# Attention with scores in 32-row tiles, computed twice, the second time turned

## What was changed

Scores take four PSUM banks, made one tensor, in place of two, and work is done in units of four batches, so that a bank holds one tile of 32 rows (four heads) for the four batches of a unit. Queries and keys each get two copies in which every other 8 (or 16) features are zero, written by ScalarE from PSUM; no DMA places keys. Scores are computed twice, as matmuls of 32 rows: first with queries on PSUM's partitions, from which VectorE takes the maximum; the maxima are split in three bf16 parts and transposed by one matmul; then with keys on the partitions, where further matmuls take the maxima off in PSUM. ScalarE's exponential reads that PSUM and writes the probabilities as the head matmuls need them. The head matmuls and the sums over keys are both taken by TensorE in 32-column tiles, and the reciprocals are spread over rows by further matmuls. A turn (`turn`) does half a unit of the first kind and half an earlier unit of the second. The mask goes through DRAM into two layouts. The first layer norm of groups 1 to 7 moves from GpSimd to ScalarE, contexts are loaded two groups ahead, and the groups are unrolled without a loop. The experts' part is the same, with other tiles for two buffers. The core of the diff (left margin cut by four):

```diff
--- before
+++ after
+    score = stack.enter_context(nc.psum_tensor("score", [P, 4, 512], F32))
+    bank = [score[:, i, :] for i in range(4)] + [stack.enter_context(nc.psum_tensor(f"bank{i}", [P, 512], F32))[:, :] for i in range(4, 8)]
+    o_bank, r_bank, misc_a, misc_b = bank[4:8]
...
+    UNIT = 4
+    LAST_UNIT = 2 * GROUPS - 1
+    FRONT, BACK = (0, 1), (2, 3)
+    LEAD = 4
+    TURNS = 4 * (GROUPS - 1)
...
+        load_ctx(0)
...
+        load_ctx(1)
...
+        sp.wait_ge(s["masked_split"], 1)
+        sp.dma_start(mask_split.rearrange("s (b k) -> b s k", k=S), mask_p[:, :, :]).then_inc(s["mask_stored"], 16)
+        sp.wait_ge(s["mask_stored"], 16)
+        for i in range(4):
+            sp.dma_start(mask_rows[32 * i:32 * i + 3, :, :].rearrange("s b k -> s (b k)"), mask_split).then_inc(s["mask_placed"], 16)
+        by_unit = mask_split.rearrange("s (u b k) -> s b u k", b=UNIT, k=S)
+        for i in range(4):
+            for part in range(3):
+                r = 32 * i + UNIT * part
+                for a in range(2):
+                    sp.dma_start(mask_cols[r:r + UNIT, :, a, :], by_unit[part]).then_inc(s["maskT_placed"], 16)
...
+        sp.wait_ge(s["zeros_made"], 1)
+        for c in range(2 * N // (8 * P)):
+            if c < GROUPS - 2:
+                sp.wait_ge(s["cT_done"], c + 1)
+                load_ctx(c + 2)
...
-        def spread(n, k):
-            wait_later(pool, s["heads_done"], n - 1)
-            pool.wait_ge(s["inverted"], n + 1)
-            pool.tensor_tensor(recip_rows[k % 2][:, :, :, :].rearrange("p a h c -> p a (h c)"),
-                               recip[:, k % 4, :].rearrange("p (a b) -> p a b", b=1).to_broadcast([P, PAIRS, 2 * DH]),
-                               half_rows[:, :, :].rearrange("p (b h) c -> p b (h c)", b=1).to_broadcast([P, PAIRS, 2 * DH]),
-                               ALU.mult).then_inc(s["recip_done"], 1)
...
+        def copy_tops(u):
+            act.wait_ge(s["tops_turned"], u + 1)
+            wait_later(act, s["shifted"], 2 * (u - 1))
+            copy(top_T[u % 2][:, :], misc_a[:, 0:P], s["tops_copied"])
+        def exp(u, rows, count):
+            act.wait_ge(s["shifted"], count)
+            wait_later(act, s["heads_done"], u - 1)
+            act.activation(probs[u % 2][:, :, rows[0]:rows[0] + 2, :].rearrange("p b i c -> p i b c"),
+                           score[:, rows[0]:rows[0] + 2, :].rearrange("p i (b c) -> p i b c", b=UNIT), ACT.Exp).then_inc(s["exp_done"], 1)
+        def copy_rT(g):
+            act.wait_ge(s["spread_done"], g + 1)
+            wait_later(act, s["oT_done"], g)
+            copy(rT[:, :], r_bank, s["rT_copied"])
...
+        def tops(u, rows, count):
+            dve.wait_ge(s["scores_done"], count)
+            wait_later(dve, s["split_done"], u)
+            v.reduce_max(top[:, rows[0]:rows[0] + 2, :], score[:, rows[0]:rows[0] + 2, :].rearrange("p i (c k) -> p i c k", k=S), AX.X
+                         ).then_inc(s["top_done"], 1)
+        def split_tops(u):
+            dve.wait_ge(s["top_done"], 2 * (u + 1))
+            if u == 0:
+                dve.wait_ge(s["x_cleared"], 1)
+            wait_later(dve, s["tops_turned"], u)
+            ch = Chain(dve, s["split_step"], 3, u)
+            ch.step(v.tensor_copy(top_parts[:, :, 0, :], top[:, :, :]))
+            ch.step(v.tensor_tensor(top_rest[:, :, :], top[:, :, :], top_parts[:, :, 0, :], ALU.subtract))
+            ch.step(v.tensor_copy(top_parts[:, :, 1, :], top_rest[:, :, :]))
+            ch.end()
+            v.tensor_tensor(top_parts[:, :, 2, :], top_rest[:, :, :], top_parts[:, :, 1, :], ALU.subtract).then_inc(s["split_done"], 1)
+        def invert(g):
+            dve.wait_ge(s["heads_done"], 2 * (g + 1))
+            wait_later(dve, s["spread_done"], g)
+            v.reciprocal(inverse[:, :], r_bank[:, 0:S]).then_inc(s["inverted"], 1)
+        def scale_heads(g):
+            dve.wait_ge(s["rT_copied"], g + 1)
+            wait_later(dve, s["attn_done"], g)
+            v.tensor_tensor(oT[g % 2][:, :], o_bank, rT[:, :], ALU.mult).then_inc(s["oT_done"], 1)
...
-        def scores(n, b, par):
-            wait_later(pe, s["shifted"], n - 1)
-            m = mask_rows[:, bass.ds(n, 1), :].to_broadcast([P, PAIRS, S])
-            bank_ = score_bank[b % 2][:, :].rearrange("p (a k) -> p a k", k=S)
-            mm(bank_, three_ones[:, :], m, start=True, stop=False)
-            mm(bank_, q_blk[par][:, b, :, :].rearrange("p h q -> p (h q)"), k_blk[par][:, :, b * S:(b + 1) * S],
-               start=False, stop=True).then_inc(s["scores_done"], 1)
-        def group_placed(half, par):
-            pe.wait_ge(s["q_copied"], 2 * (2 * half + par + 1))
-            pe.wait_ge(k_placed[par], 16 * PAIRS * (half + 1))
-        def transpose_probs(n, b, first):
-            pe.wait_ge(s["exp_done"], n + 1)
-            if not (first and b == 0):
-                pe.wait_ge(s["probsT_copied"], n)
-            for j in range(4):
-                last = nc.tensor.transpose(pt_bank[:, j * P:(j + 1) * P],
-                                           probs[b % 4][:, 2 * j:2 * j + 2, :].rearrange("p a k -> p (a k)"), ident[:, :])
-            last.then_inc(s["probsT_done"], 1)
...
+        def strip(i, n=32):
+            return slice(32 * i, 32 * i + n)
+        def operands(u, b):
+            g, at = u // 2, UNIT * (u % 2) + b
+            return (x_[g % 3][:, at, :, :].rearrange("p h k -> p (h k)") for x_ in (q_half, k_half))
+        def score_mask(u, i):
+            m = mask_rows[strip(i, 3), UNIT * u:UNIT * (u + 1), :].rearrange("s b (a k) -> s b a k", a=1).to_broadcast([3, UNIT, 2, S])
+            mm(bank[i].rearrange("p (b a k) -> p b a k", b=UNIT, a=2), all_ones[strip(i, 3), :], m, start=True, stop=False)
+        def turned_mask(u, i):
+            m = mask_cols[strip(i, 3 * UNIT), u, :, :].rearrange("s a k -> s (a k)")
+            mm(bank[i], m, own_batch[strip(i, 3 * UNIT), :, :].rearrange("s b c -> s (b c)"), start=True, stop=False)
+        def scored(u, i, b):
+            q, k = operands(u, b)
+            return mm(bank[i][:, P * b:P * (b + 1)], q[strip(i), :], k[strip(i), :], start=False, stop=b == UNIT - 1)
+        def turned_score(u, i, b):
+            q, k = operands(u, b)
+            return mm(bank[i][:, P * b:P * (b + 1)], k[strip(i), :], q[strip(i), :], start=False, stop=False)
+        def minus_top(u, i, b):
+            own = minus_own[strip(i, 24), 2 * b:2 * b + 2, :].rearrange("s a k -> s (a k)")
+            return mm(bank[i][:, P * b:P * (b + 1)], own, top_T[u % 2][strip(i, 24), :], start=False, stop=b == UNIT - 1)
+        def turn(u, rows, u_T, rows_T):
+            for i in rows:
+                score_mask(u, i)
+            for i in rows_T:
+                turned_mask(u_T, i)
+            for b in range(UNIT):
+                for i in rows:
+                    last_score = scored(u, i, b)
+                    if b == UNIT - 1 and i % 2 == 1:
+                        last_score.then_inc(s["scores_done"], 1)
+                for i in rows_T:
+                    turned_score(u_T, i, b)
+                for i in rows_T:
+                    last_turned = minus_top(u_T, i, b)
+                    if b == UNIT - 1 and i % 2 == 1:
+                        last_turned.then_inc(s["shifted"], 1)
...
+        def task_tops(u):
+            pe.wait_ge(s["split_done"], u + 1)
+            mm(misc_a[:, 0:P], top_parts[:, :, :, :].rearrange("p i s c -> p (i s c)"), ident_b[:, :], start=True, stop=True).then_inc(s["tops_turned"], 1)
+        def task_heads(u):
+            g, p = u // 2, probs[u % 2]
+            pe.wait_ge(s["exp_done"], 2 * (u + 1))
+            pe.wait_ge(s["v_copied"], 2 * (g + 1))
+            if u % 2 == 0:
+                wait_later(pe, s["oT_done"], g)
+            for b in range(UNIT):
+                at = UNIT * (u % 2) + b
+                for h2 in range(2):
+                    for i in range(4):
+                        mm(o_bank[strip(i), S * at:S * (at + 1)], v_half[g % 2][:, at, i, h2, :], p[:, b, i, S * h2:S * (h2 + 1)],
+                           start=h2 == 0, stop=h2 == 1)
+            for b in range(UNIT):
+                at = UNIT * (u % 2) + b
+                for h2 in range(2):
+                    for i in range(4):
+                        last = mm(r_bank[strip(i), 0:S], sum_to[:, at, h2, :], p[:, b, i, S * h2:S * (h2 + 1)],
+                                  start=at == 0 and h2 == 0, stop=at == BG - 1 and h2 == 1)
+            last.then_inc(s["heads_done"], 1)
+        def task_spread(g):
+            pe.wait_ge(s["inverted"], g + 1)
+            for b in range(BG):
+                for i in range(4):
+                    first = 32 * i + 4 * b
+                    heads_of = spread_to[:, first:first + 4, :].rearrange("p h c -> p (h c)")
+                    last = mm(r_bank[strip(i), S * b:S * (b + 1)], heads_of, inverse[:, :], start=True, stop=True)
```

(231 more changed lines are left out.)

647 lines of the change are left out of this document (211 added, 436 removed).

## The computation

```python
q = split_heads(layernorm(x) @ Wq + bq) / sqrt(8)       # 64 batches, 16 heads, 64 x 8
k = split_heads(ctx @ Wk + bk)
v = split_heads(ctx @ Wv + bv)
scores = einsum('bhqd,bhkd->bhqk', q, k) - 1e30 * (1 - mask)
weights = softmax(scores, axis=-1)
x = x + merge_heads(einsum('bhqk,bhkd->bhqd', weights, v)) @ Wo + bo
x = x + moe(layernorm(x), gate_w, c_fc, fc_bias, c_proj, proj_bias)   # top 2 of 8, capacity 1280 rows each
```

## Where the time went without the edit

| | before |
|---|---|
| time, median of 3 runs | 419.24 us (418.61 to 421.64) |
| the profiled execution's own time, its span | 419.95 us, 418.2 us |
| busy: PE, PEld | 324.6 us (78%), 233.4 us (56%) |
| busy: DVE, ACT, POOL | 278.8 us (67%), 189.6 us (45%), 226.3 us (54%) |
| granted TensorE clock, mean | 0.904 |

### Its profile

One profiled execution on the slowest core, in us unless ns is written; L12 is line 12 of the kernel. 1 busy time (PEld: TensorE's weight loads), 2 busy tenths in 40 slices (PEclk: granted clock), 3 DMA queues, 4 the chain that ended last, 5 costly groups with the idle time before them and its releaser, 6 DMA issues.

```text
span 418.2 us, 8230 instructions
## 1 busy us (share of the span) xinstructions
PE 324.6 (78%) x2564; PEld 233.4 (56%) x2564; DVE 278.8 (67%) x846; ACT 189.6 (45%) x344; POOL 226.3 (54%) x304
## 2 busy tenths in 40 slices
PE   2499669998998989989895500699999999999100
PEld 1155336554655645656553300598998899999100
DVE  5986727899796978969895650546655665653145
ACT  2156426766666667576645110246516534624000
POOL 7786400517748376553828575007667666757600
PEclk9999959999999999999997555699999999999755
DMA  7493921011121111203201011525325333301199
GB/s 224 140 384 109 401 75 52 1 29 51 35 63 33 50 39 29 62 26 107 66 8 33 27 51 45 133 63 158 94 83 163 92 125 104 96 28 51 42 301 301
DMA packets 44720, 41.53 MB, mean 99 GB/s; under 512 B 5582, under 2 KB 37504, under 8 KB 44688
## 3 DMA queue, kind: packets, MB, share of 16 engines
q1 hardware_dynamic: 38896, 31.17, 24.6%
q0 software_dynamic: 4992, 9.87, 6.7%
q10 hardware_dynamic: 800, 0.09, 0.2%
HBM read 18.84 MB, written 21.19 MB: 96 GB/s over the span
## 4 chain that ended last, share of the span: by engine, by line
PE 49%; issue 14%; DVE 11%; POOL 10%; DMA 7%; SPq 5%; ACT 2%; POOLq 1%; ACTq 0%; DVEq 0%
PE bank L1292 12%; PE bank L1272 10%; PE bank L1121 7%; POOL lines L434 5%; PE bank L1049 3%; POOL parts L500 3%; PE bank L1134 3%; PE bank L1146 2%; PE bank L1260 2%; DMA ctx_s<-in_ctx 2%; PE bank L1120 2%; SPq L315 2%; PE bank L1149 2%; POOL rstd L382 1%; DMA hT<-parts 1%
## 5 line engine op out<-in xcount | busy, mean ns | idle before, releaser
L500 POOL DMA_INDIRECT parts<-k_blk,y_at x80 | 79.0, 987 | 57.4 <-issue 43.7
L641 ACT ACTIVATE hT<-bank,fc_e 128x512 f32<-128x512 f32 (+1 forms) x96 | 56.0, 618 | 80.4 <-PE bank L1272 79.0
L434 POOL DMA_INDIRECT lines<-row,rows_at x64 | 63.5, 992 | 22.4 <-issue 18.4
L1121 PE MATMUL bank<-k_blk,q_blk 128*128 128x512 f32 x128 | 68.0, 614 | 0.0
L712 DVE TENSOR_REDUCE top<-bank 128x8 f32<-128x512 f32 x64 | 43.3, 677 | 37.1 <-PE bank L1121 36.6
L451 POOL TENSOR_TENSOR recip_rows<-recip,half_rows 128x128 f32<-128x128 f32 x64 | 25.7, 405 | 76.2 <-DVE recip L729 75.9
L1292 PE MATMUL bank<-pj_s,hT 128*128 128x128 f32 x560 | 65.4, 276 | 0.0
L1292 PEld LDWEIGHTS bank<-pj_s,hT 128*128 128x128 f32 x560 | 63.7, 192 | 0.0
L515 ACT ACTIVATE pT<-bank 128x512 f32<-128x512 f32 x64 | 38.0, 594 | 47.4 <-PE bank L1134 47.3
L1134 PEld LDWEIGHTS bank<-ident,probs 128*128 128x128 f32 x256 | 32.2, 142 | 33.1 <-issue 30.0
L719 DVE TENSOR_TENSOR probs<-bank,top 128x512 f32<-128x512 f32 x64 | 43.6, 681 | 0.1
(11 more groups left out here) (165 smaller groups left out, 527.7 us busy)
## 6 DMA issues: line engine op xcount, KB each, us to landing
xs<-lines SPq DMA_DIRECT2D x7, 655.0 KB, 5.2
parts<-zeros SPq DMA_DIRECT2D x8, 512.0 KB, 8.9
lines<-xs SPq DMA_DIRECT2D x6, 655.0 KB, 6.0
ctx_s<-in_ctx SPq DMA_DIRECT2D x8, 256.0 KB, 2.8
k_blk<-kT SPq DMA_DIRECT2D x64, 32.0 KB, 1.9
fc_s<-in_L_ffn_c_fc SPq DMA_DIRECT2D x8, 256.0 KB
pj_s<-in_L_ffn_c_proj SPq DMA_DIRECT2D x8, 256.0 KB
k_blk<-parts SPq DMA_DIRECT2D x3, 512.0 KB, 6.1
```

The lines of the kernel that those rows point to most:

```text
L434: pool.indirect_dma_start(lines, bass.IndirectOffsetOnAxis(ap=rows_at[par][:, t, k:k + 1], axis=0), row[par][:, t, :], None, bounds_check= ...
L500: pool.indirect_dma_start(parts, bass.IndirectOffsetOnAxis(ap=y_at[par][:, j:j + 1], axis=0), y_s[par][:, j, :], None, bounds_check=2 * N ...
L641: act.activation(hT[:, c, a:b], bank[c][:, 0:b - a], ACT.Gelu, bias=fc_e[par][:, c:c + 1]).then_inc(s["gelu_done"], 1)
L1121: mm(bank_, q_blk[par][:, b, :, :].rearrange("p h q -> p (h q)"), k_blk[par][:, :, b * S:(b + 1) * S], start=False, stop=True).then_inc(s[ ...
```

## Expected

TensorE was taken as the bound: 8.5 us score turns, 7.7 heads and sums, 1.9 spreading and 6 that stay make 24.1 us a group against 25.2, 8 us over seven groups; with some 6 us at the start, 405 us (386 to 430).

## On the chip

The kernel now needs 6.0% more time.

The changed kernel took 448.69 us (median of 4 runs, 442.12 to 452.76) against 419.08 us before (418.61 to 421.64): a ratio of 1.060, 95% interval 1.055 to 1.066. It is slower by 6%. The profiled execution is the slowest of the four, 452.76 us with a span of 451.0 us; the span of before was 418.2 us.

The account below looks back on a forecast made before the run.

Parts of the forecast that it names:

- the sum: Whole kernel: TensorE's work per group added up to 24.1 us against 25.2, 8 us over seven groups, plus some 6 us at the start.
- TensorE as the bound, before and after: Attention groups: TensorE is tightest before, 54.6 of 60 us busy, and its swapped work sets 24.1 us a group against 25.2.
- the 6 us that stay: TensorE in each attention group: projections and routing, about 6 us, remain unchanged.
- The other engines fall well below TensorE: Attention: without subtraction, sums, per-batch reciprocals and zeroed key blocks, VectorE and GpSimd fall well below TensorE; no size given.
- A context loaded first, and 6 us won at the start: Start: context loaded first, no key copies by DMA, 28 small mask copies added; net some 6 us won from a 9 us load.
- The strongest way to be slower: Score passes: 32-row tiles don't overlap, costing 107 ns each, 8 us more a group less hidden waits; near 440 us.
- A tail about as long as before: After attention: the tail stays about as long, so no gain or loss was counted there.

## Review

### Why the prediction was wrong

The prediction was 405 us, in a range of 386 to 430 us, with faster likeliest; measured were 448.69 us against 419.08 us. The main cause is at the start, where the sum counted 6 us won and the trace shows 22.6 us lost: the third context is needed before it has landed. The second is in the period of a group, where TensorE's waits let its clock fall. Point by point:

- **TensorE as the bound, before and after.** This is the step that failed for the period. The sum added up TensorE's work, 24.1 us a group against 25.2 before, and took the period from it. The work itself was over-estimated, not under: at full clock a turn takes 1.6 us, a unit's heads and sums 1.0 and 0.9 us, the spreading 1.1 us, so that the new attention work (four turns, two units, one spreading) is 11.4 us a group where the prediction had 18.1. With the 6 us that stay that is 17.4 us of work by this estimate (with the matmuls added in an experiment TensorE was busy 22.2 us of 23.9 a group, 3.4 of them the added ones, which leaves 18.8), and yet a group took 27.0 us. Before, the work came in small steps of single batches, no wait of TensorE for another engine was longer than 1.3 us from 60 to 221 us, and its clock stayed at 0.98 to 1.00; after, half a unit is one large step, and TensorE waits for the copies, exponentials and maxima of the other engines: of 60 us in mid-attention VectorE and ScalarE were busy only 31 and 30 us.

- **The other engines fall well below TensorE.** True of their busy time, and the prediction took from it that the maximum, the copies and the exponential cost nothing. Their latency is on the chain. ScalarE copies keys, normalises, takes an exponential and copies queries before it comes to the maxima for which TensorE waits up to 2.8 us. Moving the 1.64 us of layer norm out of that row alone gave 445.2 us, as without it, since the wait came back in front of other work.

- **The clock.** The sum has no term for it and so took full clock for granted, which the windows of attention before have (0.98 to 1.00). After, the granted clock was 0.77 between 60 and 120 us and 0.83 between 120 and 180 us: behind eleven of the twelve waits of 1.65 to 2.75 us between 60 and 225 us it stood at 0.50 (1.2 GHz) for 3 to 7 busy microseconds, and one turn took 3.0 us in place of 1.6. Eight matmuls a group that compute nothing, laid over those waits, brought the clock to 1.00 and a group from 27.0 to 23.9 us, and the kernel from 445.2 to 433.4 us; the same eight behind the waits made it 460.3 us. So the fallen clock costs 3.1 us a group, beside 4.7 us in which TensorE stands idle, and without it the rebuilt group is faster than the old one (25.0 us). That 23.9 us lies so near the forecast of 24.1 is luck: the forecast had some 5 to 7 us too much work in it and no waits. The page "TensorE: Matmul & The Clock Gate" of the Trainium skill, section "HAM oscillation — how this bites in real kernels", tells of a kernel whose engine falls back to the low clock at every wait for data and pays for it each time; the trace agrees for eleven of these twelve waits, with waits for other engines in place of waits for data.

- **A context loaded first, and 6 us won at the start.** The sign was wrong, and this is the main cause of the outcome: 22.6 of the 32.8 us by which the two profiled spans differ are there at the first group's residual. Only the contexts of groups 0 and 1 are loaded first, as they were before. The change looks two groups ahead, so it needs the third context inside group 0, and that load still stands behind six fills of 655 KB each. They are issued only when GpSimd has made the tile of fill values, at 39.6 us; the load goes out behind them at 45.5 us, takes 10.4 us where the median context load takes 3.6, and lands at 55.9 us. Before, TensorE had all of group 0 to do meanwhile and waited 7.1 us; after, with a quarter of it done, it waited 26.2 us. The prediction read the 9 us of that load in the chain of waits as time to be won, and didn't ask at what point of the new order the same load is needed. With the loads of two contexts issued ahead of the fills, and nothing else changed, the kernel took 427.5 us, 17.7 us less than the 445.2 us without the edit.

- **The strongest way to be slower** was named as tiles of 32 rows that don't overlap, 440 us. The time went that way, beyond 440 us, but the reason was wrong. In a turn at the start 32 score passes took 0.89 us, 28 ns each, where a pass of full height had cost 107 ns: 3.8 run together. The page "TensorE: Matmul & The Clock Gate" of the Trainium skill, section "Measured speedup vs the span model", gives 3.07 for four tiles of 32 rows; by it, the trace agrees that such tiles overlap, and shows somewhat more.

- **A tail about as long as before.** It grew by 6.2 us, from the last residual to the experts. In the trace GpSimd has 20 scatters of 1.27 us left behind its last inverse square root, where it had 16, which is 5.1 us; sending those four earlier took 3.2 us off this stretch. Another 2.4 us were lost behind it, in the experts' part; no run looked for their cause.

With early contexts and the added matmuls together the kernel took 415.9 us against 421.6 us for the kernel before, and 412.4 us against 419.5 us with the tail mended too. The kernel with the rebuilt attention is then the faster one, as forecast, though by less and with matmuls added that compute nothing: the forecast fell on a load that is needed earlier and on waits behind which the clock halves.

### What to carry to other kernels

When a change looks further ahead, find for each load the new moment at which it is needed, and what stands before it in its queue; a wait that was hidden behind a group's work can come into the open though the load lands no later (here at 55.9 us against 56.3). When a change makes steps larger, draw the chain of one period across all engines and not only the sum of the busiest: a group with some 17 to 19 us of TensorE work took 27.0 us here. And where TensorE will pause for some two microseconds in each period, reckon with 3 to 7 us of work at half clock behind each pause, or give it something to do in the pause; in front of the waits that helped by 12 us, behind them it cost 15.

### What the runs showed of the hardware

- In the kernel after, eleven of the twelve pauses of 1.65 to 2.75 us between 60 and 225 us were followed by a fall of the clock from 1.00 to 0.50. The length of a pause alone doesn't decide it: the pause of 1.70 us that ended at 115.6 us was not followed by a fall (the clock stood at 1.00 until 128 us), while four others of the same 1.7 us were; nor was a pause of 2.09 us that ended at 139.0 us in the kernel with the added matmuls alone (1.00 until 148 us). In the kernel before, the longest single wait of TensorE for another engine between 60 and 221 us was 1.3 us, and its clock stood at 0.99 from 60 to 120 us and at 1.00 from 120 to 225 us.

- TensorE stopped in the middle of the head matmuls for up to 3.3 us with no releaser shown. In the kernel with early contexts and the added matmuls (timeline of TensorE, then busy time by stretch):

```profile
56.19 1.03 PE L1134 MATMUL bank<-probs,v_both 128*32 128x64 f32 x57
60.50 0.33 PE L1134 MATMUL bank<-probs,v_both 128*32 128x64 f32 x4 [3.28 <-issue]
```

```profile
57.00:60.00 3.00, 0.22 (x15) 0.05 (x4) 0.23 (x1) 0.33 (x1) 0.00 (x0) 0.96 1.04 325
```

  The DMA engines are full in that stretch, and the other engines do next to nothing. Another such pause, of 2.09 us, stands in the kernel with only the added matmuls, behind a stretch with a DMA share of 1.00. But a shorter one, of 1.11 us, stands in the kernel after at a DMA share of 0.01. The unrolled program has 13327 instructions against 8230; that instructions arrive late behind bulk transfers would fit the first two and not the third, no run tested it, and it stays open.
